# Second attention: parts split in the projection, a new order of the maxima, and sums in halves

## What was changed

- The projection writes, beside the f32 queries and keys, their high and middle bf16 parts: ScalarE copies the high part, VectorE makes the middle one from PSUM, SyncE stores both (QS1, KS1). The attention loads them; its own splits on ScalarE and VectorE are gone.
- At the start of the attention the units use three pairs of PSUM banks in turn. Units run five tiles ahead, not four.
- One unit of a tile stands between the two pairs of scores, the other behind the second pair and ahead of the product with the values (before: one ahead of the product, one behind it).
- ScalarE adds the far bias to the maxima, VectorE reduces them, TensorE transposes the f32 result, and the three parts are split from PSUM, by ScalarE and VectorE in turn at successive tiles; SyncE moves each part by a DMA of its own.
- The sums are taken at tile 0. POOL adds tiles 0 to 14 in halves of two heads; the last tile is added by ones-matmuls on TensorE.

```diff
 project_qkv1
+                    act.activation(parts[:, m, 0], proj_ps[:, m % 4, :], ACT.Copy, scale=SCALE if m < 4 else 1.0).then_inc(high_ready, 1)
                     act.activation(full[:, m, :], proj_ps[:, m % 4, :], ACT.Copy, scale=SCALE if m < 4 else 1.0).then_inc(full_ready, 1)
...
+                        dve.scalar_tensor_tensor(parts[:, m, 1], proj_ps[:, m % 4, :], SCALE if m < 4 else 1.0, parts[:, m, 0],
+                                                 ALU.mult, ALU.subtract).then_inc(mid_ready, 1)
...
+                        sp.dma_start((QS1 if m < 4 else KS1)[bass.ds(b * 2 + m % 4 // 2, 1), :, :, m % 2, bass.ds(t0, CHUNK)].rearrange("a p c t -> (a p) c t"),
+                                     parts[:, m]).then_inc(full_stored[m], 16)
 relative_attention
-    LAG = 4
+    LAG = 5
+        unit_ps = lambda s, k, early: (max_ps[:], t_ps[:, 0:2], t_ps[:, 2:4])[(s * NU + k) % 3 if early else 0]
...  POOL
-                for J in range(1, NT):
+                for J in range(1, NT - 1):
...
+                    for p in range(NP):
+                        hs = slice(2 * p, 2 * p + 2)
...
+                        pool.tensor_tensor(total[:, s % 2, hs], before, probs[:, n % 3, hs], ALU.add).then_inc(added, 1)
...  ACT
+            def far_maxima(s):
+                act.wait_ge(max_done, (s + 1) * NU)
...
+                            m = act.activation(part_max[:, s % 2, odd, p, :, keys], part_max[:, s % 2, odd, p, :, keys], ACT.Identity,
+                                               bias=cb[:, h, rel:rel + 1])
+                        if J == LAST_UNIT + 2:
+                            far_maxima(s + 1)
+                        if J == LAST_UNIT + 3:
+                            high_maxima(s + 1)
+                        if J == LAST_UNIT + 4:
+                            mid_maxima(s + 1)
...  PE
                         scores(*following, 0)
-                        for u in late:
-                            max_unit(*u)
-                        late = []
+                    more = late + more
+                    if more and (J != 1 or s == 0):
+                        max_unit(*more.pop(0))
+                    if following[0] < NSTEP:
                         scores(*following, 1)
-                    if more:
-                        max_unit(*more[0])
+                    if more and (J > 0 or s == 0):
+                        max_unit(*more.pop(0))
                     product(s, J)
-                    if J == SUMS_AT and s > 0:
+                    if J == 0 and s > 0:
                         sums(s - 1)
-                        late = more[1:]
-                    elif len(more) > 1:
-                        max_unit(*more[1])
-                    if J == LAST_UNIT and s + 1 < NSTEP:
+                    elif J < 3 and more:
+                        max_unit(*more.pop(0))
+                    late = more
+                    if J == LAST_UNIT + 3 and s + 1 < NSTEP:
                         turn_maxima(s + 1)
...  DVE
+            def rest_maxima(s):
+                dve.wait_ge(nm_high, s + 1)
+                dve.tensor_tensor(rest_ps(s), turned_ps(s), nmT[:, 0, :], ALU.subtract).then_inc(nm_rest, 1)
+
+            def low_maxima(s):
+                dve.wait_ge(nm_mid, s + 1)
+                dve.tensor_tensor(nmT[:, 2, :], rest_ps(s), nmT[:, 1, :], ALU.subtract).then_inc(nm_low, 1)
```

More of the change, by code:

```diff
@@ L1497, in _ @@
                     ch = it * 2 + u
+                    for m in range(8):
+                        dve.wait_ge(full_ready, ch * 8 + m + 1 + 1)
+                        dve.scalar_tensor_tensor(parts[:, m, 1], proj_ps[:, m % 4, :], SCALE if m < 4 else 1.0, parts[:, m, 0],
+                                                 ALU.mult, ALU.subtract).then_inc(mid_ready, 1)
                     dve.wait_ge(v_ready, ch + 3)
@@ L1599, in relative_attention, with far_sides @@
         group = lambda s: s // 4 % NG
-        sums_of = lambda s, J: s * (NT - 1) + max(1, J)
+        added_by = lambda s, J, p: (s * (NT - 2) + max(1, J) - 1) * NP + p + 1
+        turned_ps = lambda s: pv_ps[0:4 * GH, s % 2, 0:P]
+        rest_ps = lambda s: pv_ps[0:4 * GH, s % 2, P:2 * P]
+        def far_sides(s):
+            q4 = s % 4
+            return [(keys, rel) for keys, rel in ((slice(0, q4), 0), (slice(q4 + 1, NCH), 20)) if keys.start < keys.stop]
         def near(s, J):
@@ L1641, in store_y, with load_ks, load_qs, load_rows @@
                 sp.dma_start(Y1T[s // 4 // NG, group(s), :, (s % 4) * CHUNK:(s % 4 + 1) * CHUNK], yT[:, s % 2, :]).then_inc(y_stored[s % 2], 16)
-            load_k(0)
-            load_q(0)
+            def load_ks(w, p):
+                if w:
+                    sp.wait_ge(max_done, (4 * w - 1) * NU + (p + 1) * NU // NP)
+                sp.dma_start(ks[:, :, p, :], KS1[w, :, :, p, :]).then_inc(ks_loaded[p], 16)
+            def load_qs(s):
+                if s > 1:
+                    sp.wait_ge(max_done, (s - 1) * NU)
+                sp.dma_start(qs[:, s % 2], QS1[s // 4, :, :, :, (s % 4) * CHUNK:(s % 4 + 1) * CHUNK]).then_inc(qs_loaded[s % 2], 16)
+            def load_rows(s):
+                if s == 0:
+                    sp.wait_ge(hot_set, 4)
+                if s > 1:
+                    sp.wait_ge(t_ready, (s - 1) * 2 * NT)
+                for part, split in enumerate((nm_high, nm_mid, nm_low)):
+                    sp.wait_ge(split, s + 1)
+                    sp.dma_start(qx[ONE + part:64 + ONE + part + 1:64, s % 2].rearrange("o p (t k) -> o (p t) k", k=P),
+                                 nmT[:, part, :]).then_inc(rows_loaded, 16)
+            load_ks(0, 0)
+            load_qs(0)
             sp.dma_start(cb[:], conv.rearrange("(a h) r -> a h r", a=1).broadcast_to([P, NH, 21])).then_inc(cb_loaded, 16)
@@ L1659, in _ @@
             load_v(1)
+            load_rows(0)
             for s in range(NSTEP):
+                renewed = s % 4 == 2 and s // 4 + 1 < NB * NG
+                if s + 2 < NSTEP and not renewed:
+                    load_qs(s + 2)
+                if renewed:
+                    load_ks(s // 4 + 1, 0)
+                    load_qs(s + 2)
                 if s >= 1:
                     store_y(s - 1)
+                if renewed:
+                    load_ks(s // 4 + 1, 1)
+                if s + 1 < NSTEP:
+                    load_rows(s + 1)
                 if s + NQ < NSTEP:
@@ L1724, in copy_sums, with high_maxima, mid_maxima @@
                 act.activation(sums_sb[:], max_ps[:, 0, :], ACT.Copy).then_inc(sums_copied, 1)
-            def maxima_rows(s):
-                act.wait_ge(nm_turned, s + 1)
[L1728 to L1742, removed]
+            def far_maxima(s):
+                act.wait_ge(max_done, (s + 1) * NU)
+                for p in range(NP):
+                    for odd in range(2):
+                        h = group(s) * GH + 2 * p + odd
+                        for keys, rel in far_sides(s):
+                            m = act.activation(part_max[:, s % 2, odd, p, :, keys], part_max[:, s % 2, odd, p, :, keys], ACT.Identity,
+                                               bias=cb[:, h, rel:rel + 1])
+                m.then_inc(far_added, 1)
+            def high_maxima(s):
+                act.wait_ge(nm_turned, s + 1)
+                if s > 0:
+                    act.wait_ge(rows_loaded, s * 48)
+                act.activation(nmT[:, 0, :], turned_ps(s), ACT.Copy).then_inc(nm_high, 1)
+            def mid_maxima(s):
+                act.wait_ge(nm_rest, s + 1)
+                act.activation(nmT[:, 1, :], rest_ps(s), ACT.Copy).then_inc(nm_mid, 1)
+            act.wait_ge(cb_loaded, 16)
+            far_maxima(0)
+            high_maxima(0)
+            mid_maxima(0)
             for s in range(NSTEP):
@@ L1745, in _ @@
                     n = s * NT + J
-                    if n >= 3:
-                        act.wait_ge(added, sums_of((n - 3) // NT, (n - 3) % NT))
                     for p in range(NP):
                         hs = slice(2 * p, 2 * p + 2)
+                        if n >= 3 and (n - 3) % NT < NT - 1:
+                            act.wait_ge(added, added_by((n - 3) // NT, (n - 3) % NT, p))
                         if near(s, J):
@@ L1775, in max_unit @@
                 if k == 0:
-                    pe.wait_ge(q_mid, s + 1)
+                    pe.wait_ge(qs_loaded[s % 2], (s // 2 + 1) * 16)
                 if s % 4 == 0 and k % (4 * NCH) == 0:
-                    pe.wait_ge(k_mid, w * NP + p + 1)
-                if s * NU + k > 0:
+                    pe.wait_ge(ks_loaded[p], (w + 1) * 16)
+                if early:
+                    if s * NU + k >= 3:
+                        pe.wait_ge(max_done, s * NU + k - 2)
+                else:
                     pe.wait_ge(max_done, s * NU + k)
-                if k == 0 and s > 1:
-                    pe.wait_ge(nm_copied, s)
-                if k == 2 * (LAG + SUMS_AT) + 1 and s > 1:
+                if k == 2 * LAG + 1 and s > 1:
```

(105 more changed lines are left out.)

129 lines of the change are left out of this document (44 added, 85 removed).

## The computation

```python
def _L1_attn_ref(x, mask, W_qk, W_v, W_out, b_out, conv):   # x: (2, 2048, 256)
    HEADS, DIM_QK, MAX_POS = 8, 64, 10
    q, k = jnp.split(x @ W_qk, 2, axis=-1)       # then to (b, h, n, 64)
    v = x @ W_v                                  # then to (b, h, n, 32)
    dots = jnp.einsum('bhid,bhjd->bhij', q, k) * DIM_QK ** -0.5
    dist = jnp.clip(seq[None, :] - seq[:, None], -MAX_POS, MAX_POS) + MAX_POS
    attn = jax.nn.softmax(dots + conv[:, dist][None], axis=-1)
    out = jnp.einsum('bhij,bhjd->bhid', attn, v)
    return out.transpose(0, 2, 1, 3).reshape(b, n, h * dv) @ W_out + b_out
```

## Baseline

| | before |
|---|---|
| time, median of 3 (us) | 5778.03 (5774.61 to 5786.84) |
| profiled execution: time, span (us) | 5785.29, 5783.7 |
| PE busy, share of the span | 4084.8 us, 71% |
| DVE busy | 3279.1 us, 57% |
| ACT busy | 2235.0 us, 39% |
| POOL busy | 2118.5 us, 37% |
| mean granted TensorE clock | 0.824 |

### One profiled run, no edit

The page is one execution under the profiler, slowest core; times in us unless marked ns, Lnnn a source line. Parts: engine busy times, 40 slices in busy tenths (PEclk is TensorE's granted clock), DMA queues, the critical chain, the costliest instruction groups (busy, mean ns, idle before and its releaser), DMA issues. The chain is left out here.

```text
span 5783.7 us, 62936 instructions
## 1 busy us (share of the span) xinstructions
PE 4084.8 (71%) x20549; PEld 1785.7 (31%) x20549; DVE 3279.1 (57%) x7342; ACT 2235.0 (39%) x2944; POOL 2118.5 (37%) x1079
## 2 busy tenths in 40 slices
PE   4325777838677367768677778498578788888886
PEld 2213454625455311112121112352122232222223
DVE  4314696918769456768566677302255655655551
ACT  1015354444526125536544637222123333333332
POOL 0020101110110424435433436101037677777685
PEclk9666799967989657769767878798779999999998
DMA  4630202121120423131123320142300010000002
GB/s 171 222 126 32 84 31 88 62 100 42 62 99 20 161 73 102 38 97 31 41 75 87 86 71 10 68 173 89 104 1 10 8 33 10 30 10 8 10 5 93
DMA packets 222113, 385.34 MB, mean 67 GB/s; under 512 B 36032, under 2 KB 160444, under 8 KB 210672
## 3 DMA queue, kind: packets, MB, share of 16 engines
q1 hardware_dynamic: 194560, 245.48, 13.9%
q0 software_dynamic: 24752, 135.43, 6.5%
q10 hardware_dynamic: 2496, 0.59, 0.0%
HBM read 239.07 MB, written 141.77 MB: 66 GB/s over the span
## 5 line engine op out<-in xcount | busy, mean ns | idle before, releaser
L1703 POOL TENSOR_TENSOR a_total<-a_total,a_probs 128x2048 f32<-128x2048 f32 x224 | 1016.5, 4538 | 299.0 <-ACT a_probs L1754 290.8
L1079 POOL TENSOR_TENSOR a_probs<-a_probs,a_FFT 128x1024 f32<-128x1024 f32 (+1 forms) x320 | 653.5, 2043 | 932.1 <-ACT a_probs L1144 931.3
L1278 DVE CUSTOM_DVE_ANT_0 a_trash<-a_max_ps,a_FF 128x512 f32<-128x512 f32 (+3 forms) x1280 | 732.6, 607 | 209.6 <-PE a_max_ps L1183 180.3
L1754 ACT ACTIVATE a_probs<-a_t_ps 128x1024 f32<-128x1024 f32 x512 | 513.8, 1024 | 729.4 <-PE a_t_ps L1809 403.6
L1183 PE MATMUL a_max_ps<-a_kg,a_qg 96*128 96x512 bf16 (+3 forms) x1280 | 522.8, 447 | 297.2 <-DVE a_part_max L1278 180.9
L1911 DVE TENSOR_REDUCE a_part_max<-a_max_ps 128x2 f32<-128x1024 f32 x384 | 470.5, 1225 | 365.3 <-PE a_max_ps L1788 363.6
L1788 PE MATMUL a_max_ps<-a_ks,a_qs 64*128 64x512 bf16 x3072 | 453.1, 404 | 205.6 <-DVE a_part_max L1911 127.7
L814 PE MATMUL e_count_ps<-s_FFT,ident_bf 128*128 128x256 bf16 (+1 forms) x2976 | 431.4, 297 | 230.5 <-DVE s_FFT L883 230.5
L1804 PE MATMUL a_t_ps<-a_qg,a_kg 64*128 64x512 f32 x2048 | 566.8, 633 | 32.8 <-ACT a_probs L1754 32.8
L1163 ACT ACTIVATE a_probs<-a_probs 128x2048 f32<-128x2048 f32 (+1 forms) x320 | 527.9, 1651 | 26.8 <-ACT a_nmT L1136 22.7
L1204 PE MATMUL a_t_ps<-a_qg,a_kg 99*128 99x512 bf16 (+3 forms) x1280 | 412.6, 425 | 113.8 <-DMA a_qg<-a_nmT 100.1
(11 more groups left out here) (289 smaller groups left out, 5331.8 us busy)
## 6 DMA issues: line engine op xcount, KB each, us to landing
a_qg<-QS SPq DMA_DIRECT2D x32, 384.0 KB, 9.6
a_kg<-KS SPq DMA_DIRECT2D x8, 1536.0 KB, 9.4
a_vg<-V SPq DMA_DIRECT2D x12, 1024.0 KB, 13.9
a_kg<-KS SPq DMA_DIRECT2D x8, 1152.0 KB, 10.9
XT<-l_ln_xt SPq DMA_DIRECT2D x16, 512.0 KB, 2.6
p_xt<-XT POOLq DMA_DIRECT2D x16, 512.0 KB, 4.2
V<-p_v SPq DMA_DIRECT2D x8, 1024.0 KB, 6.3
QA<-p_full SPq DMA_DIRECT2D x32, 256.0 KB, 3.8
```

Source lines behind the costliest of these rows:

```text
L1079: pool.tensor_tensor(out, out, FFT[:, J:J + 1, c0:CHUNK].broadcast_to([P, 2, CHUNK - c0]), ALU.subtract).then_inc(t_added[1], 1)
L1278: dve.tensor_tensor_reduce(trash[:, k % 2, 0:w], max_ps[:, k % 2, 0:w], FF[:, t, ch * CHUNK:ch * CHUNK + w], 1.0, -BIG, ALU.subtract, ALU.max,
L1703: pool.tensor_tensor(total[:, s % 2], before, probs[:, n % 3], ALU.add).then_inc(added, 1)
L1754: act.activation(probs[:, n % 3, hs, :], t_ps[:, hs, :], ACT.Exp).then_inc(exp_done, 1)
```

## Forecast, written ahead of the run

Bound where the change acts by TensorE, its waits between matmuls and, at the start, two engines alternating. Steps 180, last step 15, start 50, less 10 for the projection: about 235 us less, 5545 us, range 5480 to 5640.

## Measured

Faster: a run takes 3.1% less time than it did.

The kernel went from 5782.11 us to 5605.51 us (medians of four executions each, in the same job): ratio 0.9694, 95% interval 0.9678 to 0.9711, 176.6 us less.

The account below looks back on a forecast made before the run.

Parts of the forecast that it names:

- The step that failed: In a tile of the attention: scores between its two units hide a 1225 ns reduction; calm tile 4.7 us, from 5.03.
- The sum for the steps: Second attention: a step falls from 92 us to 80 to 82; over nearly fifteen steps 165 to 190 us less.
- The start: Start of the attention: three PSUM pairs instead of one for 40 units, VectorE sets the pace; about 50 us less.
- The projection: In the projection: twice the bytes of stores should cost 5 to 15 us.
- The step's end: Each step: 3 to 4 us of stall as maxima rows come later, about 2 us for four more sum matmuls.
- POOL and the last step: POOL keeps fourteen tiles of sixteen and doesn't bind; the last step, without units, ends about 15 us earlier.
- The other side: Maxima chain stalls every step by 15 us, clock falls, stores bind the projection: about 5830 us; slower was given 0.04.

## Review

### Why the prediction was right in the whole and wrong in its parts

The forecast was 5545 us in a range of 5480 to 5640, about 235 us less; 176.6 us less was measured (5782.11 to 5605.51 us).

**The main cause of the gain: TensorE waits less for VectorE, in three places.** Three runs put a price on them. With one pair of PSUM banks put back at the start the kernel took 5676.18 us, 70.7 us more than with the whole change. With the bf16 parts from the projection as the only change, the kernel before fell by 56.3 us. With the chain of the maxima packed into one tile the kernel took 5657.92 us, 52.4 more. The mechanisms were those that the prediction named. The three make 179.4 us, near the 176.6 measured, but so close a sum is partly chance: the runs start from different kernels (two from the kernel after, one from the kernel before), the 6.0 us that the second gains at the start are not additional to the first, the packed chain is the new one and not the old, and the runs were timed apart from the whole change (the kernel before took 5784.88 us beside them and 5782.11 beside it).

**Where a step's seven microseconds went.** From one tile's product with the values to the next is that tile's time; these are means over 13 steps, and a calm tile is one with neither sums nor the chain of the maxima. The parts from the projection took 3.4 us off a step (94.0 to 90.6 in the run with them alone). The chain of the maxima made its tile 6.7 us longer than a calm one in that run and makes its two tiles 2.8 us longer together after the change: about 4.0 us gained. The sums made their tile 4.0 us longer, with a wait of 1.62 us for ScalarE behind them; at tile 0, with the units that they move, they make four tiles 2.6 us longer together: about 1.5 us gained, though TensorE now adds the last tile too. Calm tiles, 0.1 us longer each, took back about 1.9 us. No run tests the new place of the sums, the halves on POOL or the units' fifth tile of lead by itself, so that share is read from the traces alone.

**The step that failed: a score pair between the two units hides a reduction of 1225 ns, so that a calm tile takes 4.7 us and a step 80 to 82 us.** The tile takes 5.06 us after the change, 5.03 before, and the step 87.0 us. The cover was too short: the reduction begins when the first unit's last matmul is done (4401.73 us in the trace) and ends at 4402.96, while the scores between the units would have let the second unit start at about 4402.61; it started at 4403.02, 0.4 us late. In the old place the cover was the product: there a unit started 1.40 us after the product, where scores start 1.00 us after it, so by this estimate it was 0.4 us late as well (0.33 to 0.42 us of it idle). And the scores that now stand straight behind the product take 1.13 us, where behind a unit they take 1.02. So the new order lost as much to the reduction as the old one, and a tenth of a microsecond besides. With the units put back at their old places the kernel took 5620.51 us, not clear of the 5605.51 of the whole change, with a calm tile of 4.94 us. With each reduction taken over half its columns and the other half left out, the tile falls to 4.64 us, the step to 78.3 and the kernel to 5457.72 us: the reduction is what limits the tile. So the 165 to 190 us forecast for the steps with units became 96 us (90.8 in thirteen steps, 5.6 ahead of the first output), none of it from calm tiles.

**The sum for the steps had a slip of its own.** From 92 us to 80 to 82 us is 10 to 12 us a step, and over nearly fifteen steps 150 to 180 us, not 165 to 190. And 92 us was one step: the mean of thirteen was 94.0, from 90.2 to 101.4.

**The start: right in mechanism, mis-sized.** 50 us were forecast from VectorE's busy time; from first load to first scores it was 143.3 us before and 78.0 after, 65.3 us less. The estimate didn't follow the units one by one: 2.79 us each by turns, at half clock, against 1.24 us with three pairs, for some 40 units, makes 62 us.

**The projection: 5 to 15 us more were forecast, none was measured.** From its first matmul to its last copy it took 141.0 us before and 140.5 after. DMA is busy 0.83 of the time there, up from 0.48, but TensorE's waits for DMA are as before (one of 15.7 us for its first input); TensorE stays the limit. The 5 to 15 us were not worked out from a row.

**The step's end: 3 to 4 us of stall and 2 us for the sums were forecast; 2.3 us of stall came** (1.26 us for ScalarE and 1.07 us for the rows in the step looked at), at full clock, and 2.6 us for the sums and the units that they move.

**POOL and the last step.** POOL doesn't bind, as forecast; with the halved reductions its additions ran back to back, so it may be close behind. The end after the last unit gained 11.3 us over two outputs, where 15 were forecast for the last step.

**The other side didn't come.** The chain's hand-offs cost the 2.3 us above in a step and not 15, and the stores nothing. That the total lay inside the range is partly luck: the steps gained some 85 us less than forecast, the start and the projection some 30 us more, and the range was 160 us wide.

### What to carry to other kernels

A tile's calm period and the stalls between tiles are two different sums: this change made the first no shorter (5.03 and 5.06 us) and took its whole gain in the steps from the second. Before work is counted as hidden, set the time from the producer's end to the consumer's start against what really runs between the two, and look at what the move costs the neighbours; here 1.23 us of reduction had a cover that ended 0.4 us too early. And where two engines take turns on one buffer, more buffers pay twice when the turn-taking also holds TensorE at half clock: 0.50 was granted over the start with one pair, 0.76 with three.

### What the runs showed of the hardware

**VectorE waited for POOL where both its inputs lay in SBUF.** In the kernel before, the subtraction that splits the queries took 1.22 us at the start, when POOL stood still, and 2.68 us in the median; the small additions of the far bias took 0.19 us in the median and up to 3.19. The timeline of the kernel before shows how:

```profile
4395.98 18.52 POOL L1703 TENSOR_TENSOR a_total<-a_total,a_probs 128x2048 f32<-128x2048 f32 x4
...
4412.78 2.81 DVE L1880 TENSOR_TENSOR a_qs<-a_qg,a_qs 128x1024 bf16<-128x1024 f32 x1
...
4414.89 5.07 POOL L1703 TENSOR_TENSOR a_total<-a_total,a_probs 128x2048 f32<-128x2048 f32 x1 [0.38 <-ACT a_probs L1754]
...
4419.21 0.90 DVE L1917 TENSOR_TENSOR a_part_max<-a_part_max,a_far 128x32 f32<-128x32 f32 x2
```

VectorE's subtraction ends at 4415.59, 1.09 us after POOL's addition (4414.50), about its time alone; POOL's next addition begins meanwhile and takes 5.07 us instead of 4.54. The small additions start at 4419.21 and end 0.15 us after that one does (4419.96). The reductions from PSUM take 1.21 to 1.23 us throughout. The Trainium skill, in "SBUF — State Buffer", section "SBUF: two separate sides", says that VectorE with two SBUF inputs and a GpSimd operation that reads SBUF take a shared pair of ports by an exclusive lock, for a whole instruction; the trace agrees. The change has neither of these operations any more; what the lock alone cost was not measured.

**Scores behind the product loaded their weights late.** In the kernel after, the weight load of a score pair starts 0.21 us ahead of its matmuls (at 4433.61) where a unit stands before it (64 rows), and together with them (at 4436.85), 1.00 us after the product began (4435.85), where the product does (128 rows). In the second of these lines nothing else was waited for ("issue"):

```profile
4433.40 0.41 PEld L1858 LDWEIGHTS a_t_ps<-a_qg,a_kg 64*128 64x128 f32 x4
...
4436.85 0.30 PEld L1858 LDWEIGHTS a_t_ps<-a_qg,a_kg 64*128 64x128 f32 x4 [0.84 <-issue]
```

The Trainium skill, in "TensorE: Matmul & The Clock Gate", section "The mechanism" (of its Part 3), says that weight loads overlap with matmuls in flight only when the row groups differ. The trace agrees, since the product takes all rows; no run separates this from another reason for the late load.

**The clock.** In the 13 steps TensorE was granted 0.94 before (2.4 GHz with stretches at 1.2), 1.00 after and 0.97 with the chain of the maxima packed into one tile. After the change each step has waits of 1.26 and 1.07 us and keeps the full clock; with the units at their old places, and waits of 1.26 and 2.25 us, four matmuls took 1.98 us behind the first of them, where they take 1.02 at full clock.
